# Flamingo layer (gated cross attention and a soft mixture of experts): inputs and weights laid out by partition in memory

## The diff under test

The host now stores x, the weights and Wr so that all that one partition of a tile needs stands in one run, and the context chunk by chunk in the same way. A load of a weight moves 128 runs of 2 KB in place of 256 rows of 1 KB; of a context chunk 128 runs of 3.2 KB in place of 256 of 1.6 KB; of W1 128 runs of 8 KB in place of 256 of 4 KB; of W2 128 runs of 8 KB in place of 1024 of 1 KB. `ctx_raw` becomes a flat tile in which each chunk is one run for each partition, and its readers go through `raw_chunk`. The bytes, the order of the loads, the instructions of the engines and the waits are the same.

```diff
-        ctx_raw = buf(early, "ctx_raw", [128, KT, TW])
+        ctx_raw = buf(early, "ctx_raw", [128, KT * TW])
...
+        def raw_chunk(c):
+            return ctx_raw[:, KT * CHUNK[c]:KT * CHUNK[c + 1]].rearrange("p (k t) -> p k t", k=KT)
...
-            eng.tensor_tensor(cT_lo[:, :, chunk(c)], ctx_raw[:, :, chunk(c)], cT_hi[:, :, chunk(c)].bitcast(fp32),
+            eng.tensor_tensor(cT_lo[:, :, chunk(c)], raw_chunk(c), cT_hi[:, :, chunk(c)].bitcast(fp32),
...
                 def load_chunk(c):
-                    end = min(CHUNK[c + 1], T)
-                    eng.dma_start(ctx_raw[:, :, CHUNK[c]:end],
-                                  ctxT[:, CHUNK[c]:end].rearrange("(k p) t -> p k t", p=128))\
-                       .then_inc(S_(f"ctx_in{c}"), 16)
+                    eng.dma_start(raw_chunk(c)[:, :, 0:real_width(c)],
+                                  ctxT[:, KT * CHUNK[c]:KT * (CHUNK[c] + real_width(c))]
+                                  .rearrange("p (k t) -> p k t", k=KT)).then_inc(S_(f"ctx_in{c}"), 16)
 
                 def load_w(n, w):
-                    eng.dma_start(w_raw[n][:, :, :], w.rearrange("(k p) n -> p k n", p=128))\
+                    eng.dma_start(w_raw[n][:, :, :].rearrange("p k n -> p (k n)"), w)\
                        .then_inc(S_(f"w{n}_in"), 16)
...
-                    eng.dma_start(w1_raw[e % 2][:, :, :], W1[e, :, :].rearrange("(k p) f -> p k f", p=128))\
+                    eng.dma_start(w1_raw[e % 2][:, :, :].rearrange("p k f -> p (k f)"), W1[e, :, :])\
...
-                    eng.dma_start(w2_raw[e % 2][:, :, :], W2[e, :, :].rearrange("(f p) d -> p f d", p=128))\
+                    eng.dma_start(w2_raw[e % 2][:, :, :].rearrange("p f d -> p (f d)"), W2[e, :, :])\
...
-                eng.dma_start(x_sb[:, :, :], x.rearrange("(i p) d -> p i d", p=128)).then_inc(S_("x_in"), 16)
+                eng.dma_start(x_sb[:, :, :].rearrange("p i d -> p (i d)"), x).then_inc(S_("x_in"), 16)
...
+    def by_partition(w):
+
+        lead, (rows, n) = w.shape[:-2], w.shape[-2:]
+        return np.moveaxis(w.reshape(*lead, rows // 128, 128, n), -3, -2).reshape(*lead, 128, rows // 128 * n)
+
+    def by_chunk(c):
+
+        n = c.shape[1]
+        w = (n + n % 2) // 4 // 2 * 2
+        first = n + n % 2 - 3 * w
+        edges = [0, first, first + w, first + 2 * w, n]
+        return np.concatenate([by_partition(c[:, i:j]) for i, j in zip(edges, edges[1:])], axis=1)
...
+        "Wr": by_partition(a["L0_ffn_Wr"]), "W1": by_partition(a["L0_ffn_W1"]), "W2": by_partition(a["L0_ffn_W2"]),
...
-        maps.append({"x": np.ascontiguousarray(x[b, part * rows_of:(part + 1) * rows_of]),
-                     "ctxT": np.ascontiguousarray(ctx[b].T), **shared})
+        maps.append({"x": np.ascontiguousarray(by_partition(x[b, part * rows_of:(part + 1) * rows_of])),
+                     "ctxT": np.ascontiguousarray(by_chunk(ctx[b].T)), **shared})
```

More of the change, by code:

```diff
@@ L16, in flamingo_rows @@
 def flamingo_rows(nc, x, ctxT, wq, wk, wv, wo, cols, rows, ident_in, Wr, W1, W2, b2, out):
-    S, D = x.shape
-    T = ctxT.shape[1]
-    E, F = W1.shape[0], W1.shape[2]
+    D = b2.shape[1]
+    E = b2.shape[0]
     DK = D // H
     KT = D // 128
-    ST = S // 128
+    ST = x.shape[1] // D
+    S = 128 * ST
+    F = W1.shape[2] // KT
     FT = F // 128
+    T = ctxT.shape[1] // KT
     EPS = 1e-5
@@ L382, in _ @@
                 eng.dma_start(rows_b[:, :], rows.broadcast_to([128, NROWS])).then_inc(S_("late_in"), 16)
-                eng.dma_start(wr_raw[:, :, :], Wr.rearrange("(k p) n -> p k n", p=128)).then_inc(S_("late_in"), 16)
+                eng.dma_start(wr_raw[:, :, :].rearrange("p k n -> p (k n)"), Wr).then_inc(S_("late_in"), 16)
                 eng.dma_start(b2_sb[:, :], b2).then_inc(S_("late_in"), 16)
@@ L416, in _ @@
             def _(eng):
-                eng.memset(ctx_raw[:, :, T:TW], 0.0).then_inc(S_("pad_made"), 1)
+                eng.memset(raw_chunk(NCH - 1)[:, :, real_width(NCH - 1):], 0.0).then_inc(S_("pad_made"), 1)
                 eng.memset(neg_half[:, :], -0.5).then_inc(S_("half_made"), 1)
@@ L483, in ctx_hi @@
                         eng.wait_ge(S_("pad_made"), 1)
-                    eng.activation(cT_hi[:, :, chunk(c)], ctx_raw[:, :, chunk(c)], ACT.Copy).then_inc(S_("c_hi"), 1)
+                    eng.activation(cT_hi[:, :, chunk(c)], raw_chunk(c), ACT.Copy).then_inc(S_("c_hi"), 1)
                 def evacuate(job):
@@ L1207 @@
     shared = {
-        "wq": across_heads(a["L0_xattn_wq"]), "wk": across_heads(a["L0_xattn_wk"]),
-        "wv": a["L0_xattn_wv"], "wo": a["L0_xattn_wo"],
+        "wq": by_partition(across_heads(a["L0_xattn_wq"])), "wk": by_partition(across_heads(a["L0_xattn_wk"])),
+        "wv": by_partition(a["L0_xattn_wv"]), "wo": by_partition(a["L0_xattn_wo"]),
         "cols": np.concatenate([columns(across_heads(a["L0_xattn_bk"])), columns(across_heads(a["L0_xattn_bq"])),
@@ L1213 @@
         "ident": np.eye(128, dtype=np.float32),
-        "Wr": a["L0_ffn_Wr"], "W1": a["L0_ffn_W1"], "W2": a["L0_ffn_W2"], "b2": a["L0_ffn_b2"],
+        "Wr": by_partition(a["L0_ffn_Wr"]), "W1": by_partition(a["L0_ffn_W1"]), "W2": by_partition(a["L0_ffn_W2"]),
+        "b2": a["L0_ffn_b2"],
     }
```

## The program it belongs to

```python
def reference(x, ctx, g_xattn, g_ffn, wq, bq, ..., Wr, br, W1, b1, W2, b2):
    xn = layernorm(x)
    q, k, v = split_heads(xn @ wq + bq), split_heads(ctx @ wk + bk), split_heads(ctx @ wv + bv)
    attn = softmax(einsum('bhsk,bhtk->bhst', q, k) / sqrt(16))
    x = x + tanh(g_xattn[0]) * (merge_heads(attn @ v) @ wo + bo)

    xt = layernorm(x).reshape(2048, 256)
    gates = entmax_bisect(xt @ Wr + br)               # alpha 1.5, over the 8 experts
    gates = where(gates > 1e-9, gates, 0.0)
    h = relu(einsum('td,edf->etf', xt, W1) + b1[:, None, :])
    y = einsum('etf,efd->etd', h, W2) + b2[:, None, :]
    return x + tanh(g_ffn[0]) * einsum('etd,te->td', y, gates).reshape(x.shape)
```

## The kernel as it stood

| | us |
|---|---|
| median of 3 runs | 230.36 (229.87 to 230.88) |
| the profiled execution | 230.7 |
| its span on the slowest core | 228.9 |
| the spans of the eight cores | 226.4 to 228.9 |
| TensorE busy | 212.2 (93%) |
| VectorE busy | 160.9 (70%) |
| ScalarE busy | 152.7 (67%) |

### Its profile

The page is one execution under the profiler, slowest core; times in us unless marked ns, Lnnn a source line. Parts: engine busy times, 40 slices in busy tenths (PEclk is TensorE's granted clock), DMA queues, the critical chain, the costliest instruction groups (busy, mean ns, idle before and its releaser), DMA issues.

```text
span 228.9 us, 4957 instructions; the slowest of 8 cores (226.4 to 228.9 us)
## 1 busy us (share of the span) xinstructions
PE 212.2 (93%) x1867; PEld 168.2 (73%) x1867; DVE 160.9 (70%) x330; ACT 152.7 (67%) x314; POOL 37.8 (17%) x54
## 2 busy tenths in 40 slices
PE   8869699899999999999889979999989999999994
PEld 8759478454554544545347979999989999999994
DVE  1657497888888787877113478698698888878652
ACT  3375233867889877677882278887686888888540
POOL 9259820000000404040400100600000000000000
PEclk9999799999999999999999999999999999999999
DMA  6962564679800000500060005536634465300001
GB/s 173 215 174 76 226 266 182 251 184 250 276 31 0 3 0 3 183 4 1 3 183 3 0 0 188 177 127 205 229 114 154 156 205 168 129 4 0 0 3 46
DMA packets 16136, 26.27 MB, mean 115 GB/s; under 512 B 1416, under 2 KB 13200, under 8 KB 16112
## 3 DMA queue, kind: packets, MB, share of 16 engines
q1 hardware_dynamic: 16112, 25.96, 35.4%
HBM read 19.98 MB, written 0.26 MB: 88 GB/s over the span
## 4 chain that ended last, share of the span: by engine, by line
PE 72%; ACT 9%; DVE 6%; DMA 5%; issue 4%; SPq 2%; POOLq 2%; ACTq 0%; DVEq 0%
PE psum L1135 18%; PE psum L1117 17%; PE psum L1054 9%; PE psum L981 7%; PE psum L925 6%; PE psum L1041 6%; ACT prob L563 5%; DMA ctx_raw<-in_ctxT 4%; DVE mx L678 3%; PE psum L918 2%; PE psum L1007 2%; POOLq L349 2%; ACT w_hi L539 1%; PE psum L996 1%; ACT o_sb L545 1%
## 5 line engine op out<-in xcount | busy, mean ns | idle before, releaser
L678 DVE TENSOR_REDUCE mx<-psum 128x2 f32<-128x800 f32 (+2 forms) x64 | 61.2, 989 | 15.7 <-PE psum L981 15.2
L563 ACT ACTIVATE prob<-psum 128x512 f32<-128x512 f32 (+1 forms) x112 | 57.3, 564 | 16.9 <-PE psum L1041 16.6
L751 DVE TENSOR_TENSOR w_lo<-w_raw,w_hi 128x512 fp32r<-128x512 f32 x56 | 38.4, 686 | 13.1 <-ACT w_hi L539 13.0
L539 ACT ACTIVATE w_hi<-w_raw 128x512 fp32r<-128x512 f32 x64 | 40.2, 629 | 0.0
L1135 PE MATMUL psum<-w_hi,h_hi 128*128 128x256 f32 x128 | 36.3, 283 | 1.2 <-issue 1.1
L1054 PE MATMUL psum<-prob,v_sb 128*17 128x256 f32 (+1 forms) x416 | 34.6, 385 | 1.8 <-ACT o_sb L545 1.8
L1135 PE MATMUL psum<-w_hi,h_lo 128*128 128x256 f32 x128 | 35.9, 281 | 0.0
L1135 PE MATMUL psum<-w_lo,h_hi 128*128 128x256 f32 x128 | 35.9, 280 | 0.0
L598 ACT ACTIVATE r_sb<-psum,cols_c 128x256 f32<-128x256 f32 x64 | 30.3, 473 | 4.7 <-PE psum L1117 3.5
L1117 PE MATMUL psum<-xT_hi,w_hi 128*128 128x256 f32 x128 | 33.2, 282 | 0.0
L1117 PE MATMUL psum<-xT_hi,w_lo 128*128 128x256 f32 x128 | 32.9, 280 | 0.0
(11 more groups left out here) (143 smaller groups left out, 277.7 us busy)
## 6 DMA issues: line engine op xcount, KB each, us to landing
w_raw<-in_W SPq DMA_DIRECT2D x16, 1024.0 KB, 6.7
k_st<-kp_hi SPq DMA_DIRECT2D x14, 200.2 KB, 2.2
k_st<-kp_lo SPq DMA_DIRECT2D x7, 200.2 KB, 2.3
ctx_raw<-in_ctxT SPq DMA_DIRECT2D x2, 400.0 KB, 9.3
q_st<-qp_hi SPq DMA_DIRECT2D x4, 128.0 KB, 2.1
ctx_raw<-in_ctxT SPq DMA_DIRECT2D x1, 402.0 KB, 3.5
ctx_raw<-in_ctxT SPq DMA_DIRECT2D x1, 399.0 KB, 10.1
wk_raw<-in_wk SPq DMA_DIRECT2D x1, 256.0 KB, 4.4
```

Of the source, the lines that this page charges most:

```text
L539: eng.activation(dst, raw, ACT.Copy).then_inc(S_("we_hi"), 1)
L563: eng.activation(prob[gs % PR][0:r, 0:len(tiles), h, :], score_bank(gs, h)[0:r, 0:S * len(tiles)] .rearrange("p (n s) -> p n s", s=S), ACT ...
L678: eng.tensor_reduce(mx2[:, g % 2, st, :, c], slot_of(item).rearrange("p (h t) -> p h t", h=HG)[:, :, 0:real_width(c)], AX.X, ALU.max).then ...
L751: eng.tensor_tensor(dst, raw, hi.bitcast(fp32), ALU.subtract).then_inc(S_("we_lo"), 1)
```

## A guess before measuring

The prediction took the load queue to bound the first 16 us and TensorE nearly everything from about 40 us. Of 2.2 us saved on four loads about 1.7 should arrive: 230.36 - 1.7 = 228.6 us, range 227.4 to 230.1.

## Measured

New time over old: 0.9937, so faster.

| | before | after |
|---|---|---|
| median, us | 230.35 (6 runs) | 228.87 (6 runs, 228.59 to 229.63) |
| ratio, 95% interval | | 0.9937 (0.9913 to 0.996) |
| the profiled execution, us | 230.7 | 228.77 |
| spans of the eight cores, us | 226.4 to 228.9 | 225.7 to 227.0 |

The account below looks back on a forecast made before the run.

Parts of the forecast that it names:

- The place: First 16 us, where the chain of waits hangs on the load queue; larger runs of W1 and W2 worth nothing.
- The term of the weights: Loads ahead of the q projection: 0.56 us less for each of wk, x, wq and wv, 2.2 us in all.
- 152 GB/s between two landings: Between wk and wq: x and wq, 512 KB in rows of 1 KB, taken to move in 3.37 us.
- 229 GB/s for a context chunk: Between wv and chunk 1: 400 KB in 1.75 us, taken as the least rate for weights and x with 2 KB runs.
- The term of the context: Context chunks at the head, runs of 3.2 KB in place of 1.6: left as they are, no gain counted.
- The chief way to a slower end: Ahead of the first maxima: longer TensorE gap, second slice at clock 0.7 costing 0.3 of 5.7 us; 232 us, slower 0.09.
- About 1.7 us: Part of the 2.2 us that should reach the q projection and move up all that follows it.

## Review

### Why the prediction was right in its total and wrong in its terms

The main cause of the 1.48 us: the queue of first loads (context, x and the four attention weights) lands earlier because each load but the last chunk asks for half as many runs, and everything up to the start of attention moves up with it. The q projection started 1.08 us earlier on the mean of the cores (14.90 to 13.82) and the first scores 1.28 us (39.46 to 38.18); with TensorE's gaps filled by 42 small matmuls in both kernels, which kept its clock from falling, the q projection started 0.99 us earlier (14.29 to 13.30). About half of the gain comes from x and the weights (0.79 us between the medians with their layout alone), half from the context (0.76 us with its layout alone); by the ratios of the runs the two are 0.46 and 0.55 us, each give or take up to 0.5.

- The place was right. The prediction put the effect into the first 16 us alone and gave W1 and W2 nothing. From the first scores to the end a core took 188.0 to 188.4 us before and 188.0 to 188.6 after, the split of expert weights waited 0.0 us in both, and the two halves of the head add up to about the whole gain.
- The term of the weights was about three times too large. It was 0.56 us for each of four loads, 2.2 us by the last of them, worked out from 152 GB/s between two landings and 229 GB/s for a context chunk. With x and the weights alone in 2 KB runs the last of the four, wv, landed 0.6 to 0.9 us earlier (10.11 us, against 11.05 and 10.71 in two executions with the old layout), and the kernel gained 0.79 us. The step that failed is reading a rate off the distance of two landings: on the same queue later loads move at the same time. On the core that the prediction read, the queue moved 616 KB between wk and wq and not 512, 187 GB/s and not 152; and when wv landed at least 148 of the 256 packets of chunk 1 had already moved, so 229 GB/s was no rate of chunk 1. From 8 to 12 us the cores moved 274 GB/s before and 281 after, all loads together. The engines were not slow at 1 KB: a packet of 1 KB took 63.5 ns and one of 2 KB 116.4 with TensorE's gaps filled (mean of the first 18 us), a difference of 0.09 us for the 16 KB that each of 16 engines moves of 256 KB.
- The term of the context was wrong: it was left at nothing without a reason, and it is 0.76 us between the medians. By the time of the packets it would be nothing: two packets of 1600 bytes took 2 x 86.8 = 173.6 ns, one of 3200 took 173.8. Chunk 0 itself lands no earlier (its split started at 4.7 us on the mean before and 4.8 after). What lands earlier is the load behind it: wk at 5.8 us with the context alone changed, against 6.1 to 6.5.
- So what counts is how many runs a load is cut into, and the time of its packets alone does not explain it. With TensorE's gaps filled and the context as changed, x and the weights in runs of 2 KB, 1 KB and 512 bytes put wv at 9.85, 10.50 and 11.33 us, and the kernel stood 2.41 us below, 1.42 us below and 0.73 us above the kernel before (part of the last step is TensorE's clock; on the cores on which it did not fall the spans were 225.49, 226.01 and 226.78 us), while 256 KB cost an engine 0.93, 0.99 and 1.01 us of packet time (8 x 116.4, 16 x 61.9, 32 x 31.5 ns). Most of the delay of wv is other loads' bytes: when it landed, the context chunks issued behind it, in longer runs, had already moved 430, 516 and 707 KB, and 277 KB more are about 1.0 us of the 1.48 us (an estimate, at the 17.3 GB/s that each of the 16 engines moved while busy). So the longer runs behind a load of many short runs go ahead of its last packets. Why they do is open (the traces do not tell which engine moved a packet), and so is why wk lands earlier behind a chunk in longer runs, for no packet of the later chunks had moved by then. The issuing engine is part of what is seen: the longest issue of an unchanged context chunk grew from 0.67 us to 0.98 and 1.60 on the mean of the cores. But wv was issued ahead of those and landed later all the same.
- The Trainium skill, DMA: Bandwidth & Descriptors, section Specifications, gives 512 bytes as the least transfer for line rate. At the level of packets this case agrees within 8%: 512 bytes in 31.5 ns are 16.3 GB/s for an engine, 2 KB in 116.4 ns 17.6. By that rule alone the kernels with the three lengths would have taken nearly the same time, and they lie 3.1 us apart, 1.3 of it on cores whose clock did not fall; the measurement decides.
- The chief way to a slower end, a longer gap of TensorE ahead of the first maxima and one more fall of its clock (a stretch at half of it), didn't come. Before, a fall cost about 1 us on its core: a core without one went from its first maxima to its first scores in 14.6 us, one with a fall between them in 15.6 to 15.7. In the timed executions 53% of the cores had a fall before and 42% after. That is no large part of the gain: with filling matmuls that took all falls away from both kernels, the change was still worth 1.46 us between the medians (1.06 by the ratios).
- About 1.7 us was forecast to arrive and 1.48 did. It came out near by luck: a term three times too large and a term missed altogether nearly cancelled.

### What to carry to other kernels

Count the runs, not only the bytes, of the loads that stand at the head of a kernel: here halving them was worth about 0.8 us for five loads of 256 KB and as much for the context (0.5 and 0.6 by the ratios), though the packets themselves moved hardly faster. Don't read a load's rate off the distance between two landings on a shared queue; vary one load's runs alone instead. Look for holes in the tile: the pad column broke each run of the last chunk in two and left it at 256 packets. On one core that chunk set the wait, though it is not shown that its runs made it late.

### What the runs showed of the hardware that was not expected

- 256 KB in 128 runs of 2 KB, 256 of 1 KB or 512 of 512 bytes cost nearly the same packet time (0.93, 0.99, 1.01 us an engine), and yet the fourth such load landed at 9.85, 10.50 and 11.33 us.
- A load's landing depends on the runs of the load ahead of it: wk, unchanged, came 0.4 to 0.7 us earlier (5.76 us, against 6.13 and 6.46) when the chunk before it had 128 runs in place of 256, while that chunk came no earlier, and before any packet of the chunks behind had moved.
- Bytes of later loads on the same queue move before an earlier load has landed, and the more so the shorter its runs: wv landed when the chunks issued after it had moved 430 KB with 2 KB runs ahead of them, 516 with 1 KB and 707 with 512 bytes.
- 42 small matmuls of TensorE on data that nobody reads, put where it waits in the first 25 us, kept the granted clock at its higher level over the head on every core of the kernel before and of the changed one, and made the kernel before 0.95 us faster. With 512-byte runs 19% of the cores had a fall all the same.
